# Sums of squares of the attention output: VectorE block transposes, group sums and one narrow matmul in place of eight one-column matmuls

## The chip, the cores and the metric

The kernel runs on one core of one Trainium2 chip. The metric is the device time of one execution in microseconds (us), lower is better. The kernel before took 738.35 us (median of 3 runs, 736.9 to 741.98).

## The reference, cut to what matters

One "macaron" block over x of 1024 tokens by 256 channels in float32: half a mixture-of-experts FFN, attention with 16 heads of dimension 128, half the same FFN again. Every addition is to x. The attention, which is where the change lies:

```python
q = (x @ Wq).reshape(B, T, H, D)          # T = 1024, H = 16, D = 128
k = (x @ Wk).reshape(B, T, H, D)
v = (x @ Wv).reshape(B, T, H, D)
q = rmsnorm(q, q_rms_w)
k = rmsnorm(k, k_rms_w)
...
scores = jnp.einsum('bthd,bshd->bhts', q, k) * scale + bias[None]
scores = jnp.where(causal[None, None], scores, -jnp.inf)
attn = jax.nn.softmax(scores, axis=-1)
y = jnp.einsum('bhts,bshd->bhtd', attn, v)
y = rmsnorm(y, subln_w)                    # y / sqrt(mean over the 128 of y*y + eps) * w
y = y.transpose(0, 2, 1, 3).reshape(B, T, H * D)
return y @ Wproj
```

The change concerns the sum of y*y over the 128 head dimensions, which the last rmsnorm needs for each head and token.

## The kernel before, in words

All engines run programs written out by hand, with semaphores between them. TensorE (`pe`) multiplies, ScalarE (`act`) copies out of PSUM, squares and takes exponentials, VectorE (`dve`) makes low parts, row minima, sums and additions, GpSimd (`pool`) squares and scales q and k and splits weights, SyncE (`sp`) loads weights by DMA. A float32 product is made of three reduced-precision products: a value is kept as a high part (`_hi`, a ScalarE copy) and a low part (`_lo`, a VectorE subtraction).

The program is: FFN 0, then the heads (`run_heads`, one `body(i, it, par)` for each i from -1 to 16), then FFN 1. The `body` of each engine walks t from 0 to 7, one block of 128 tokens (a row of the causal score matrix) after the other. In body i three heads are under way at once: head n = i+1 has its q, k and v projected (`project_qkv`, two blocks in each of t = 0 to 3; ScalarE's `qkv_row` empties the bank) and its first scores made, head i has its attention (`att`), and head i-1 (`prev`) has its last value products (t = 0 and 1), its norm and its output projection (`project_y`, t = 4 to 7). The flags `att, nxt, prev, after` say which of these exist; body 16 has only `prev`, and head 15 there is called `last_head`.

For one head and one block t the order of the attention is: `score` (TensorE), `bias_and_min` (VectorE, the custom instruction of L878, which adds the bias and takes the row's extreme into `neg_max`; semaphore `s_ttr`), `exp` (ScalarE, L594), `transpose_p` (TensorE, L1119), `pt_hi` (ScalarE, L607), `pt_lo` (VectorE, L889), `values` (TensorE, L1141). TensorE's `score(t)` waits for `s_ttr` of block t-1, since the scores share one pair of PSUM banks.

The attention output of a head stands transposed in PSUM, 128 head dimensions on the partitions and 1024 tokens in two banks of 512 (`Y_BANK`, half 0 and half 1). What follows for each half:

- ScalarE, `y_hi` (L623): copies it, times the norm's weight, to `yT_hi` (L626), then squares it to `ysq` (L629). Half 0 is done in body i at t = 7, half 1 in the next body at the end of t = 2, behind `qkv_row` of rows 4 and 5, `exp` of block 4 and `qk_rsqrt`.
- VectorE, `y_lo` (L905): waits for both and makes `yT_lo` (L909).
- TensorE, `sum_squares` (L1147), at the end of t = 3: for each of the 8 token blocks a float32 matmul whose stationary operand is a 128x128 block of `ysq` and whose moving operand is one column of ones. The result is one column of 128 sums, with tokens on the partitions.
- VectorE, `y_norm` (L912): `y_e`, then `y_t` = sums / 128 + `y_e` (L920); ScalarE `y_rsqrt` makes `y_f` of it (L633, L635); VectorE `add_projection` (L933) adds the projection times `y_f` to x. TensorE's `transpose_half` at t = 4 waits for `y_t` (`s_yt`), since it writes the bank in which the sums stand.

For the last head the two halves are summed apart, half 0 at t = 2 and half 1 at t = 3. At the start, VectorE goes from `ffn(0)` straight to `norm_stats(3)` (L716), `normalise(3)` (L732) and `stream_lo(3)` of the second half of x.

## Time and profile before

| | |
|---|---|
| median of 3 runs | 738.35 us (736.9 to 741.98) |
| the profiled execution | 739.14 us |
| its span in the trace | 737.4 us |
| TensorE busy | 693.9 us (94% of the span), mean granted clock 0.981 |
| VectorE busy | 466.8 us (63%) |
| ScalarE busy | 457.8 us (62%) |
| GpSimd busy | 300.8 us (41%) |

The page gives the engines' busy time, the span in slices, the chain of work that ended last, and the costliest groups of instructions. Times in it are those of one execution on the chip. "PE" is TensorE's matmuls, "PEld" its loads of stationary operands, which overlap the matmuls. The time between the span and the device time, 1.74 us, lies around the profiled program.

### The profile page before, as it was taken

What the parts mean: (1) busy time and instruction counts of PE and PEld (TensorE: products, weight loads), DVE (VectorE), ACT (ScalarE), POOL (GpSimd) and SP (SyncE); (2) the same over time, 40 slices, a digit from 0 to 9 for tenths busy, and PEclk for the clock granted to TensorE, in tenths of its full rate; (3) what the DMA queues carried; (4) which work ended last, traced back from release to release, by engine and by line L of the source; (5) the groups of instructions that cost most, each with busy time, mean ns of one, the idle gap of its engine ahead of it and who ended that gap; (6) DMA issues with size and microseconds to landing.
All of it is one profiled execution on the core that took longest, in us unless ns stands there. A gap on an engine that the chain in (4) does not pass through costs nothing.

```text
span 737.4 us, 13942 instructions
## 1 busy us (share of the span) xinstructions
PE 693.9 (94%) x4690; PEld 649.2 (88%) x4690; DVE 466.8 (63%) x1116; ACT 457.8 (62%) x1022; POOL 300.8 (41%) x193
## 2 busy tenths in 40 slices
PE   3899977999999999999999999999999999879996
PEld 2688866989999999999999999999999998758885
DVE  6745563567584856758485675848567586676454
ACT  5434445767676776767677676767767675454342
POOL 3355425444453443445344354534435330203442
PEclk9999987999999999999999999999999999989999
DMA  6182000000000000000000000000000000106510
GB/s 195 63 240 88 1 1 21 2 22 19 19 23 7 23 7 21 11 25 21 7 21 7 21 8 28 21 7 21 7 0 7 8 1 1 45 1 166 146 34 30
DMA packets 18321, 25.81 MB, mean 35 GB/s; under 512 B 2704, under 2 KB 10096, under 8 KB 18288
## 3 DMA queue, kind: packets, MB, share of 16 engines
q1 hardware_dynamic: 18288, 25.38, 11.9%
q8 instruction: 19, 0.31, 0.2%
q14 instruction: 14, 0.11, 0.1%
HBM read 24.26 MB, written 1.11 MB: 34 GB/s over the span
## 4 chain that ended last, share of the span: by engine, by line
PE 84%; DVE 7%; ACT 5%; issue 2%; POOL 1%; DMA 0%; DVEq 0%; ACTq 0%; POOLq 0%
PE ps L1109 18%; PE ps L1141 14%; PE ps L1090 13%; PE ps L1023 12%; PE ps L1119 8%; PE ps L1056 6%; PE ps L1183 5%; PE ps L1164 4%; PE ps L1155 3%; DVE srow L732 1%; DVE bn L716 1%; PE ps L1002 1%; DVE pT_lo L889 1%; DVE x L933 1%; ACT srow L594 1%
## 5 line engine op out<-in xcount | busy, mean ns | idle before, releaser
L889 DVE TENSOR_TENSOR pT_lo<-ps,pT_hi 128x512 fp32r<-128x512 f32 (+1 forms) x192 | 101.8, 552 | 94.8 <-ACT pT_hi L607 94.8
L423 POOL TENSOR_TENSOR sq<-qkv 128x1024 f32<-128x1024 f32 x32 | 60.7, 1896 | 167.0 <-ACT qkv L601 167.0
L594 ACT ACTIVATE srow<-srow,neg_max 128x128 f32<-128x128 f32 (+7 forms) x128 | 98.9, 773 | 32.4 <-DVE neg_max L878 32.2
L601 ACT ACTIVATE qkv<-ps 128x384 f32<-128x384 f32 x128 | 62.5, 489 | 89.9 <-PE ps L1109 88.0
L1090 PE MATMUL ps<-kT,qT_hi 128*128 128x512 f32 (+3 forms) x384 | 110.2, 368 | 4.0 <-DVE qT_lo L894 2.8
L878 DVE CUSTOM_DVE_ANT_0 srow<-ps,alibi 128x128 f32<-128x128 f32 (+7 forms) x128 | 96.3, 753 | 5.3 <-issue 5.1
L607 ACT ACTIVATE pT_hi<-ps 128x512 fp32r<-128x512 f32 (+1 forms) x192 | 86.5, 485 | 11.5 <-PE ps L1119 10.7
L429 POOL TENSOR_TENSOR qkv<-qkv,qk_r 128x1024 f32<-128x1024 f32 x32 | 60.8, 1900 | 78.1 <-ACT qk_r L621 78.1
L1141 PE MATMUL ps<-pT_hi,v_hi 128*128 128x256 f32 x320 | 90.3, 282 | 1.5 <-DVE pT_lo L889 1.5
L1109 PE MATMUL ps<-w_hi,xT_hi 128*128 128x384 f32 x256 | 90.2, 352 | 1.4 <-DVE xT_lo L740 1.4
L1141 PE MATMUL ps<-pT_lo,v_hi 128*128 128x256 f32 x320 | 90.2, 282 | 0.0
L1141 PE MATMUL ps<-pT_hi,v_lo 128*128 128x256 f32 x320 | 90.0, 281 | 0.0
L1109 PE MATMUL ps<-w_lo,xT_hi 128*128 128x384 f32 x256 | 87.3, 341 | 0.0
L1109 PE MATMUL ps<-w_hi,xT_lo 128*128 128x384 f32 x256 | 87.0, 340 | 0.0
L1119 PE MATMUL ps<-ident,srow 128*128 128x128 f32 x576 | 85.7, 276 | 0.5 <-DVE pT_lo L889 0.4
L550 ACT ACTIVATE qkv<-ps 128x512 f32<-128x512 f32 x52 | 30.6, 598 | 70.0 <-PE ps L1023 70.0
L1090 PEld LDWEIGHTS ps<-kT,qT_hi 128*128 128x128 f32 x384 | 63.5, 192 | 11.1 <-DVE qT_lo L894 3.6
L755 DVE TENSOR_TENSOR srow<-ps,qkv 128x512 f32<-128x512 f32 x52 | 35.7, 691 | 55.1 <-ACT qkv L550 41.6
L1119 PEld LDWEIGHTS ps<-ident,srow 128*128 128x128 f32 x576 | 67.2, 143 | 2.9 <-issue 0.7
L1090 PE MATMUL ps<-kT,qT_lo 128*128 128x512 f32 (+1 forms) x192 | 66.9, 349 | 0.0
L1141 PEld LDWEIGHTS ps<-pT_hi,v_hi 128*128 128x128 f32 x320 | 61.2, 191 | 1.8 <-DVE pT_lo L889 1.7
L1141 PEld LDWEIGHTS ps<-pT_lo,v_hi 128*128 128x128 f32 x320 | 61.3, 192 | 0.0
(144 smaller groups left out, 1724.1 us busy)
## 6 DMA issues: line engine op xcount, KB each, us to landing
raw<-w_qkv SPq DMA_DIRECT2D x16, 384.0 KB, 3.0
raw<-w_proj SPq DMA_DIRECT2D x16, 128.0 KB, 2.0
qT_hi<-cw_dram SPq DMA_DIRECT2D x8, 256.0 KB, 5.8
qT_lo<-cw_dram SPq DMA_DIRECT2D x8, 224.0 KB, 4.6
raw<-w_down SPq DMA_DIRECT2D x2, 768.0 KB, 6.5
x<-x_in SPq DMA_DIRECT2D x2, 512.0 KB, 4.0
qT_lo<-cw_dram SPq DMA_DIRECT2D x8, 128.0 KB, 4.4
qT_lo<-cw_dram SPq DMA_DIRECT2D x4, 256.0 KB, 3.9
```

The lines of the kernel that those rows point to most:

```text
L423: pool.tensor_tensor(sq[:, :, :], qk, qk, ALU.mult).then_inc(s_sq, 1)
L429: pool.tensor_tensor(qk, qk, r, ALU.mult).then_inc(s_qkn, 1)
L594: act.activation(row, row, ACT.Exp, bias=neg_max[:, par, t:t + 1], scale=-1.0, accum_out=row_sum[:, par, t:t + 1]).then_inc(s_exp, 1)
L601: act.activation(qkv[:, tb, :], ps[:, M_BANK + tb % 2, 0:3 * D], ACT.Copy).then_inc(s_row, 1)
L607: act.activation(pair_part(pT_hi, t, b0, nb), chunk_bank(t, c, nb), ACT.Copy).then_inc(s_pthi, 1)
L878: dve.tensor_tensor_reduce(out=srow[:, P * ROW_AT[t]:P * ROW_AT[t] + k], in0=scores[:, 0:k], in1=alibi[:, par, T - k:T], scale=1.0, scalar ...
L889: dve.tensor_tensor(pair_part(pT_lo, t, b0, nb), chunk_bank(t, c, nb), pair_part(pT_hi, t, b0, nb).bitcast(F32), ALU.subtract).then_inc(s_ ...
L1023: last = pe.matmul(ps[:, bank, :], weights[:, c, jt * P:(jt + 1) * P], part[:, c, half * HT:(half + 1) * HT], start=n == 0, stop=n == 3)
L1090: last = pe.matmul(scores[:, k], a[:, par, q], b[:, par, k], start=n == 0, stop=n == 2)
L1109: last = pe.matmul(ps[:, M_BANK + tb % 2, 0:3 * D], a[:, c, tb * P:(tb + 1) * P], b[:, c, :], start=m == 0, stop=m == last_of)
L1119: last = pe.transpose(ps[:, PT_BANK + (FIRST[t] + c) % 2, b * P:(b + 1) * P], srow[:, (ROW_AT[t] + b0 + b) * P:(ROW_AT[t] + b0 + b + 1) * ...
L1141: last = pe.matmul(out_, a[:, par, s, :], b[:, PAIR_AT[u] + s, first:], start=s == 0 and m == 0, stop=s == blocks - 1 and m == 2, skip_gro ...
```

## The change

The kernel gets three buffers, `ysqT`, `folded` and `regroup`, and two constants made once on VectorE between `ffn(0)` and `norm_stats(3)`: `fold_ident` (128x32, four identities of 32 below each other) and `regroup` (four copies of it side by side, 128x128).

For each half of 512 tokens VectorE now runs `fold_squares`: it transposes `ysq` in blocks of 32 by 32 (`dve.transpose`, 128x512), after which each partition holds 16 groups of 32 elements, a group being 32 head dimensions of one token; it then sums each group (128x16 out of 128x512, into `folded`). The sums of the four groups of 32 partitions for one token still have to be added: TensorE does this with one matmul with `regroup` as the stationary and the 32 columns of `folded` as the moving operand (16 columns at a time for the last head). The result stands on all four strips of 32 partitions, of which `y_norm` picks the right one for each strip, with four instructions of 32 partitions for the former one or two of 128.

ScalarE squares before it copies in `y_hi`, and half 1 is done right behind `pt_hi` of block 2, ahead of `qkv_row` of row 4. The square waits for the fold of the same half of the head before (`s_fold`) instead of its sums (`s_yss`). `fold_squares` of half 0 stands at the end of VectorE's t = 0, that of half 1 at t = 2 ahead of `y_lo`. `sum_squares` on TensorE waits for `s_fold`.

```diff
--- before.py
+++ after.py
@@ -102,6 +102,12 @@
         yT_hi = sb("yT_hi", [P, T], F32R)
         yT_lo = sb("yT_lo", [P, T], F32R)
         ysq = sb("ysq", [P, T])
+        FOLD = 32
+        CELLS = P // FOLD
+        ysqT = sb("ysqT", [P, HT])
+        folded = sb("folded", [P, T // FOLD])
+        fold_ident = sb("fold_ident", [P, FOLD])
+        regroup = sb("regroup", [P, CELLS, FOLD])
         up_a = sb("up_a", [P, CC, JPAD], F32R)
         up_b = sb("up_b", [P, CC, JPAD], F32R)
         down = kT[:, :, :, :].rearrange("p a b t -> p (a b t)")[:, 0:JT * C].rearrange("p (t c) -> p t c", t=JT)
@@ -141,7 +147,6 @@
         y_t = sb("y_t", [P, TB])
         y_ln = sb("y_ln", [P, TB])
         y_f = sb("y_f", [P, TB])
-        ones = sb("ones", [P, 1])
         neg_max = sb("neg_max", [P, 2, TB])
         row_sum = sb("row_sum", [P, 2, TB])
         q_w_sb = sb("q_w_sb", [P, 1])
@@ -170,9 +175,10 @@
         A_BANKS, B_BANKS, G_BANK, ACC_BANK = (0, 1, 4), (2, 3, 5), 6, 6
         scores = ps[:, 0:2, :].rearrange("p a t -> p (a t)")
 
-        def y_sums(last_head, half):
-
-            return ps[:, half if last_head else X_BANK[0], half * HB:(half + 1) * HB]
+        def y_sums(last_head, halves):
+
+            cells = slice(halves[0] * HB * CELLS, (halves[-1] + 1) * HB * CELLS)
+            return ps[:, halves[0] if last_head else X_BANK[0], cells]
 
 
 
@@ -206,6 +212,7 @@
         s_gw, s_qs, s_lg1, s_cast_b1 = sem("s_gw"), sem("s_qs"), sem("s_lg1"), sem("s_cast_b1")
         s_bn, s_mv, s_xn, s_xTlo = sem("s_bn"), sem("s_mv"), sem("s_xn"), sem("s_xTlo")
         s_nm = sem("s_nm")
+        s_tsq, s_fold, s_regroup = sem("s_tsq"), sem("s_fold"), sem("s_regroup")
         s_rt_dve = sem("s_rt_dve")
         s_m, s_h, s_hlo, s_acc = sem("s_m"), sem("s_h"), sem("s_hlo"), sem("s_acc")
         s_ttr, s_ptlo, s_qkss, s_xlo = sem("s_ttr"), sem("s_ptlo"), sem("s_qkss"), sem("s_xlo")
@@ -383,7 +390,6 @@
                                pattern=[[-1, P]], channel_multiplier=1).then_inc(s_const, 1)
             pool.memset(epst[:, :], EPS).then_inc(s_const, 1)
             pool.memset(slope_step[:, :], SLOPE_STEP)
-            pool.memset(ones[:, :], 1.0)
 
             pool.memset(lower[:, :, :], 1.0).then_inc(s_zeroed, 1)
             pool.wait_ge(s_zeroed, 2)
@@ -622,11 +628,11 @@
 
             def y_hi(h, half):
                 act.wait_ge(s_pv, 2 * h + half + 1)
+                need(act, s_fold, 2 * (h - 1) + half + 1)
+                act.activation(ysq[:, half_columns(half)], ps[:, Y_BANK[half], :], ACT.Square).then_inc(s_ysq, 1)
                 need(act, s_pj, 4 * (h - 1) + 2 * half + 2)
                 act.activation(yT_hi[:, half_columns(half)], ps[:, Y_BANK[half], :], ACT.Copy, scale=y_scale[:, :])\
                     .then_inc(s_yhi, 1)
-                need(act, s_yss, h)
-                act.activation(ysq[:, half_columns(half)], ps[:, Y_BANK[half], :], ACT.Square).then_inc(s_ysq, 1)
 
             def y_rsqrt(h, part, blocks):
                 act.wait_ge(s_yt, h + part + 1)
@@ -648,6 +654,8 @@
                         qk_rsqrt(n, 0)
                     if att:
                         pt_hi(i, t)
+                    if prev and t == 2:
+                        y_hi(i - 1, 1)
                     if nxt and t < HB:
                         qkv_row(n, 2 * t)
                     if att and t < 2:
@@ -680,8 +688,6 @@
                         act.activation(wp_hi[:, :], wpraw[:, 1 - par, :], ACT.Copy).then_inc(s_wphi, 1)
                     if nxt and att and t == 2:
                         qk_rsqrt(n, 0)
-                    if prev and t == 2:
-                        y_hi(i - 1, 1)
                     if prev and att and t == 3:
                         y_rsqrt(i - 1, 0, slice(0, TB))
                     if prev and not att and t in (2, 3):
@@ -859,6 +865,11 @@
             dve.wait_ge(s_in_b, 16)
             dve.tensor_copy(up_b[:, 1, 0:J], stage_b[:, 1, :]).then_inc(s_cast_b1, 1)
             ffn(0)
+            dve.tensor_reduce(fold_ident[:, :], ident[:, :].rearrange("p (a k) -> p k a", k=FOLD), AX_X, ALU.add)\
+                .then_inc(s_regroup, 1)
+            dve.wait_ge(s_regroup, 1)
+            dve.tensor_copy(regroup[:, :, :], fold_ident[:, :].unsqueeze(1).to_broadcast([P, CELLS, FOLD]))\
+                .then_inc(s_regroup, 1)
             dve.wait_ge(s_acc, 4)
             norm_stats(3)
             normalise(3)
@@ -909,6 +920,15 @@
                 dve.scalar_tensor_tensor(yT_lo[dst], ps[:, Y_BANK[half], :], y_scale[:, :], yT_hi[dst].bitcast(F32),
                                          ALU.mult, ALU.subtract).then_inc(s_ylo, 1)
 
+            def fold_squares(h, half):
+
+                dve.wait_ge(s_ysq, 2 * h + half + 1)
+                dve.transpose(ysqT[:, :], ysq[:, half_columns(half)]).then_inc(s_tsq, 1)
+                dve.wait_ge(s_tsq, 2 * h + half + 1)
+                cells = slice(half * HB * CELLS, (half + 1) * HB * CELLS)
+                dve.tensor_reduce(folded[:, cells], ysqT[:, :].rearrange("p (j k) -> p j k", k=FOLD), AX_X, ALU.add)\
+                    .then_inc(s_fold, 1)
+
             def y_norm(h, par, part, halves, last_head):
 
                 if part == 0:
@@ -916,9 +936,12 @@
                     dve.scalar_tensor_tensor(y_e[:, :], sums, EPS, sums, ALU.mult, ALU.mult).then_inc(s_ye, 1)
                 dve.wait_ge(s_yss, h + part + 1)
                 dve.wait_ge(s_ye, h + 1)
-                for half in halves:
-                    last = dve.scalar_tensor_tensor(y_t[:, half_blocks(half)], y_sums(last_head, half), 1.0 / D,
-                                                    y_e[:, half_blocks(half)], ALU.mult, ALU.add)
+                blocks = slice(halves[0] * HB, (halves[-1] + 1) * HB)
+                cells = y_sums(last_head, halves).rearrange("p (b j) -> p b j", j=CELLS)
+                for j in range(CELLS):
+                    rows = slice(j * FOLD, (j + 1) * FOLD)
+                    last = dve.scalar_tensor_tensor(y_t[rows, blocks], cells[rows, :, j], 1.0 / D, y_e[rows, blocks],
+                                                    ALU.mult, ALU.add)
                 last.then_inc(s_yt, 1)
 
             def add_projection(h, u, last_head):
@@ -963,7 +986,10 @@
                         qk_sum(n, 0)
                     if prev and not att and t == 2:
                         y_norm(i - 1, 1 - par, 0, (0,), True)
+                    if prev and t == 0:
+                        fold_squares(i - 1, 0)
                     if prev and t == 2:
+                        fold_squares(i - 1, 1)
                         y_lo(i - 1, 1)
                     if prev and att and t == 3:
                         y_norm(i - 1, 1 - par, 0, (0, 1), False)
@@ -1144,18 +1170,14 @@
                 if u % 2 and part:
                     last.then_inc(s_pv, 1)
 
-            def sum_squares(h, half, last_head):
-
-                if last_head:
-                    pe.wait_ge(s_ysq, 2 * h + half + 1)
-                else:
+            def sum_squares(h, last_head, halves=(0, 1)):
+
+                if not last_head:
                     pe.wait_ge(s_ylo, 2 * (h + 1))
-                for b in range(HB):
-                    tb = half * HB + b
-                    last = pe.matmul(y_sums(last_head, half)[:, b:b + 1], ysq[:, tb * P:(tb + 1) * P], ones[:, :],
-                                     start=True, stop=True)
-                if half or last_head:
-                    last.then_inc(s_yss, 1)
+                pe.wait_ge(s_fold, 2 * h + halves[-1] + 1)
+                cells = slice(halves[0] * HB * CELLS, (halves[-1] + 1) * HB * CELLS)
+                pe.matmul(y_sums(last_head, halves), regroup[:, :, :].rearrange("p a k -> p (a k)"), folded[:, cells], start=True,
+                          stop=True).then_inc(s_yss, 1)
 
             def transpose_half(use, half, ready, count, blocks):
                 pe.wait_ge(ready, count)
@@ -1207,7 +1229,8 @@
                     if nxt and t == 7:
                         score(n, 1 - par, 1)
                     if prev and not att and t == 2:
-                        sum_squares(i - 1, 0, True)
+                        pe.wait_ge(s_regroup, 2)
+                        sum_squares(i - 1, True, (0,))
                     if prev:
                         for q in projections_at(att, t):
                             project_y(i - 1, q, TB * n + 7 if nxt else TB * H - 1 if att else None)
@@ -1220,8 +1243,9 @@
                     if nxt and t < HB:
                         project_qkv(n, 2 * t + 1)
                     if prev and t == 3:
-                        for half in ((0, 1) if att else (1,)):
-                            sum_squares(i - 1, half, not att)
+                        if isinstance(i, int) and i == 1:
+                            pe.wait_ge(s_regroup, 2)
+                        sum_squares(i - 1, not att, (0, 1) if att else (1,))
 
             run_heads(pe, body)
             transpose_stream(4)
```

## Rows read from the trace of the kernel before

**Rows 1.** Chain that ended last: start, us, what; the first and last of fourteen.
```profile
171.01 1.68 PE ps L1155 x16
...
592.01 1.68 PE ps L1155 x16
```

**Rows 2.** Windows: length, busy us (x) PE PEld DVE ACT POOL, clock, DMA, GB/s.
```profile
397.45:429.84 32.39, 32.39 (x238) 31.32 (x237) 21.60 (x56) 23.07 (x53) 14.39 (x8) 1.00 0.05 16
```

**Rows 3.** Timeline of TensorE, one head: start, us, what, [idle before].
```profile
365.12 1.84 PE L1155 MATMUL ps<-ones,ysq 128*128 128x1 f32 x16
366.82 0.74 PE L1119 MATMUL ps<-ident,srow 128*128 128x128 f32 x5
...
368.63 0.60 PE L1164 MATMUL ps<-ident,qkv 128*128 128x128 f32 x4
...
371.07 0.71 PE L1090 MATMUL ps<-kT,qT_hi 128*128 128x512 f32 x2
```

**Rows 4.** The line of the sums: duration ns min/median/max, first and last start.
```profile
L1155 PEld LDWEIGHTS ps<-ones,ysq x256: 186/192/192, 170.7 to 641.5; 128*128 128x128 f32 x128
L1155 PE MATMUL ps<-ones,ysq x256: 167/250/271, 170.9 to 641.5; 128*128 128x1 f32 x128
```

**Rows 5.** Timeline of ScalarE in the same head.
```profile
359.96 0.49 ACT L601 ACTIVATE qkv<-ps 128x384 f32<-128x384 f32 x1 [1.22 <-PE ps L1109]
...
362.25 0.69 ACT L626 ACTIVATE yT_hi<-ps,y_scale 128x512 fp32r<-128x512 f32 x1
362.84 0.59 ACT L629 ACTIVATE ysq<-ps 128x512 f32<-128x512 f32 x1
...
367.62 0.75 ACT L607 ACTIVATE pT_hi<-ps 128x512 fp32r<-128x512 f32 x2
```

**Rows 6.** Timeline of VectorE in the same head.
```profile
353.50 0.42 DVE L889 TENSOR_TENSOR pT_lo<-ps,pT_hi 128x256 fp32r<-128x256 f32 x1 [1.71 <-ACT pT_hi L607]
...
360.14 1.22 DVE L902 TENSOR_REDUCE qk_ss<-sq 128x8 f32<-128x1024 f32 x1
363.53 0.75 DVE L909 SCALAR_TENSOR_TENSOR yT_lo<-ps,y_scale,yT_hi 128x512 fp32r<-128x512 f32 x1 [2.16 <-ACT ysq L629]
...
364.80 0.95 DVE L878 CUSTOM_DVE_ANT_0 srow<-ps,alibi 128x768 f32<-128x768 f32 x1
...
367.00 0.23 DVE L920 SCALAR_TENSOR_TENSOR y_t<-ps,y_e 128x4 f32<-128x4 f32 x2 [1.16 <-PE ps L1155]
...
369.04 1.09 DVE L878 CUSTOM_DVE_ANT_0 srow<-ps,alibi 128x896 f32<-128x896 f32 x1
```

**Rows 7.** VectorE groups by form: xcount | busy us, mean ns | idle.
```profile
L809 DVE TENSOR_TENSOR ysq<-ysq 128x512 f32<-128x512 f32 x2 | 1.4, 692 | 0.1
...
L811 DVE TENSOR_REDUCE r_d<-ysq 128x64 f32<-128x512 f32 x2 | 1.3, 674 | 0.0
...
L785 DVE RECIPROCAL r_rd<-r_d 128x64 f32<-128x64 f32 x2 | 1.1, 552 | 0.1
```

**Rows 8.** The line of y_t: duration ns min/median/max, first and last start.
```profile
L920 DVE SCALAR_TENSOR_TENSOR y_t<-ps,y_e x32: 149/156/163, 172.7 to 642.1; 128x4 f32<-128x4 f32 x32
```

**Rows 9.** Timeline of body 15, in which no next head is projected.
```profile
617.58 0.75 DVE L909 SCALAR_TENSOR_TENSOR yT_lo<-ps,y_scale,yT_hi 128x512 fp32r<-128x512 f32 x1 [2.12 <-ACT ysq L629]
...
618.39 1.95 PE L1155 MATMUL ps<-ones,ysq 128*128 128x1 f32 x16 [1.27 <-DVE yT_lo L909]
```

**Rows 10.** Windows of body 15, columns as in rows 2.
```profile
620.50:625.50 5.00, 5.00 (x29) 4.85 (x27) 2.96 (x9) 2.47 (x8) 0.00 (x0) 0.66 0.00 0
```

**Rows 11.** Timeline of the end of the attention (body 16).
```profile
639.20 0.59 ACT L629 ACTIVATE ysq<-ps 128x512 f32<-128x512 f32 x1
...
639.90 0.75 DVE L909 SCALAR_TENSOR_TENSOR yT_lo<-ps,y_scale,yT_hi 128x512 fp32r<-128x512 f32 x1 [0.29 <-ACT ysq L629]
...
642.25 1.41 DVE L716 BATCH_NORM_STATS2 bn<-x 128x6 f32<-128x256 f32 x4
```

**Rows 12.** Timeline of VectorE between FFN 0 and the attention.
```profile
103.87 1.41 DVE L716 BATCH_NORM_STATS2 bn<-x 128x6 f32<-128x256 f32 x4
```

## The prediction

> **What bounds the kernel now.** I read the chain that ended last first: the sums of squares (L1155) stand in it once in every head, the first fourteen times with 1.68 us of TensorE and its weight loads [rows 1]. Then the windows: in one period of 32.39 us TensorE is busy for all 32.39, at full clock, while VectorE has 21.60 and ScalarE 23.07 of work [rows 2]. So in the heads the time is TensorE's own work, and what is taken from it is gained as long as no other engine becomes late. Then TensorE's timeline at the sums, to see the room that the eight products really take: L1155 starts at 365.12 and the next transposes at 366.82 [rows 3], so 1.70 us, 0.2125 us for each product. The 1.84 us of that row are longer only because the last matmul's modelled end overlaps. One such matmul has a single moving column and yet takes 0.25 us, behind a load of 0.19 us [rows 4]: what is paid is the float32 weight load and its passes, eight times. Last I read VectorE and ScalarE around the same moment, for the slack that the change must fit into [rows 5, 6].
>
> **TensorE, the term that pays.** Eight loads and matmuls of one column become one load and one matmul of 32 columns. No float32 product of two full operands with 32 columns is in the trace. From below its room is 0.21 us, that of a one-column product if the load sets the pace [rows 3]; from above 0.44 us, load and matmul end to end (0.19 + 0.25) [rows 4]. I take 0.25, near the low end, since the one-column products already ran load under matmul. That is 1.70 - 0.25 = 1.45 us for a head, for the fourteen heads whose sums are made in the full bodies: 14 x 1.45 = 20.3 us (17.6 to 20.9 at the bounds).
>
> The Trainium skill (TensorE: Matmul & The Clock Gate, section "Back-to-back issue gap") puts all free sizes from 1 to 64 columns at about the same 60 cycles, by which 32 columns cost no more than one. The rows have only the one-column case; by the page the room would be 0.21 and the term 14 x 1.49 = 20.9 us.
>
> **VectorE, what is added.** A fold is a block transpose 128x512 and a sum of 32-element groups over 128x512. The sum has a row, 674 ns for a reduction of 512 elements [rows 7]. The transpose has none. From below: 0.42, the row of half as many elements (pT_lo, 128x256) [rows 6], which is what two elements at a time would give. From above: the slowest form per element here is the reciprocal, 552 ns for 64 elements; in proportion to 512 elements with nothing taken off it would be 4.4 us [rows 7]. I take 0.69, the row of the plain 128x512 instruction from SBUF to SBUF [rows 7], since a transposed write is still one element out for one in. With 0.03 between the two a fold is 1.4 us, 2.8 us for a head, plus four strips of y_t at 0.156 [rows 8] for the 0.23 of before, so 0.4. VectorE goes from 21.6 to about 24.8 us in a period of about 30.9: it is not full. What counts is where each piece falls.
>
> - Half 0 goes into the end of t = 0, where VectorE sat idle for 1.71 us before pT_lo at 353.50 [rows 6]. 1.4 us fits, with 0.3 over. Late next would be pT_lo of block 1.
> - Half 1 stands between the reduction of L902, which ends at 361.36, and y_lo, which starts at 363.53 after 2.16 us of waiting for ScalarE's square [rows 6]. The fold runs from 361.3 to 362.7. y_lo then starts at 362.65 and not at 363.53, if the square is ready. So this fold costs nothing either, and everything behind it on VectorE moves forward by 0.88: the bias and minimum of block 5 from 364.80 to 363.9 [rows 6].
>
> **ScalarE, what is moved.** Square (0.59) and copy (0.69) of half 1 stood at 362.25 and 362.84. They now go in front of the qkv copy at 359.96, before which ScalarE was idle for 1.22 us [rows 5]. Issued back to back the two take 1.19 (362.25 to 362.84, and 0.6 more). They fill that gap and delay nothing by more than 0.05. The square is ready at about 359.3, two us before the fold asks for it. No DMA is moved; behind the moved pair are only ScalarE's own copies. The new wait of the square, for the fold a head earlier, has long been met.
>
> **Does TensorE find its inputs 1.45 us earlier?** After the sums it reaches the transposes of block 4 at 365.37, score(6) 0.5 later at 365.87, the transposes of q and k that need y_t at 367.18 (368.63 before), and score(7) at 369.62 (371.07 before) [rows 3].
> - score(6) needs the minimum of block 5: 363.9 + 0.95 + 0.1 = 364.95. Slack 0.9.
> - y_t: matmul at 365.12, with 0.3 and a handover of 0.15 VectorE starts it at 365.57; four strips of 0.156, should they not overlap, end at 366.2. Slack 1.0.
> - score(7) needs the minimum of block 6, which stands behind exp of block 5, a qkv copy, y_ln, y_f and pT_hi. Before, pT_hi started at 367.62 [rows 5] and the minimum was done at 369.04 + 1.09 + 0.1 = 370.2 [rows 6], 2.6 later. Now exp starts at 364.95, and with y_t at 366.2 pT_hi starts at about 366.7, so the minimum is there at 369.25. Slack 0.4, the smallest that I find. If the covers were gone, 1.4 us for each fold is 2.8 us a head, more than the gain.
>
> **Ends of the attention.** Body 15 has no next head to fill TensorE. There it waited 1.27 us for y_lo before the sums [rows 9]. y_lo itself waited 2.12 us for ScalarE's square, which is now early, but the two folds take 2.8 us of VectorE ahead of it. I expect the sums to start about where they did, and of the shorter sums' 1.45 some 0.95 to be left, because score(6) then waits for the minimum of block 5. Bounds: 0 and 1.45. In the same body the granted clock falls to 0.66 over 5 us [rows 10], a stretch that mixes the two levels of 2.4 and 1.2 GHz, so about 1.7 us are lost (5 x 0.34); TensorE had idled 1.27 us two microseconds before. If the fall goes away this comes on top; I leave it out of the sum and keep it for the range. In body 16 the fold and y_lo are on the path: the square is done at 639.2 instead of 639.79 [rows 11], the fold ends at 640.7 and y_lo starts at 640.62 instead of 639.90, 0.7 later; the second y_t has four strips and not one, 0.2. VectorE's statistics at 642.25 [rows 11], behind both, come 0.9 later (0.7 to 1.5).
>
> **Start.** The two instructions that make the constants stand right ahead of the statistics at 103.87 [rows 12], and that is the path into the first head. From the two reductions (674 ns for 512 elements [rows 7], 1.22 us for 1024 [rows 6]: 1.06 ns an element) 128 elements take 0.27 each, so 0.5 us (0.3 to 0.7) lost.
>
> **Sum.** 20.3 + 0.95 - 0.9 - 0.5 = 19.85 us. The profiled execution took 739.14 us, so 719.3; it lies 0.8 above the median of the runs shown, and from 738.35 the sum gives 718.5.
>
> **The rivals.**
> - *VectorE gives part of it back.* The slack before score(7) is 0.4 us. If the transpose takes 1.4 us, twice my value, the fold of half 1 and all behind it is 0.7 later, 0.3 of it beyond the slack, in each of 14 heads: 4.3 us back, 722.8. At 2 us it is 0.91 a head, 12.7 us back, 731. For it: no row of a transpose, and the smallest slack is 0.4. Against: VectorE would still idle some 6 us in a period (30.9 less 24.8).
> - *It ends slower: the block transpose is a slow form.* The place is the fold of half 1, in front of y_lo. With t the transpose, the lateness beyond the slack is t - 0.69 - 0.4, and the gain is gone at t = 0.69 + 0.4 + 1.45 = 2.54 us. At 3.5 us, under the bound of the reciprocal, it is 2.41 late: 718.5 + 14 x 2.41 = 752, and about 3 more for the fold on the path in body 16, 755. For it: one form here takes 8.6 ns an element. Against: every other 512-element form lies near 0.69.
> - *TensorE gains nothing.* If the 32 columns of a full float32 product cost like several loads, or another engine's wait fills the place of the sums, the time is that of before plus the ends, 739. For it: only that a busy TensorE hides the slack of others. Against: two of the inputs have 0.9 us and more.
> - *The clock fall of body 15 goes too*: 716.8, inside the forecast.
>
> **How the numbers follow.** Forecast 0.80 (with the clock fall gone or not); part given back 0.13; slower 0.03; no gain 0.04. The predicted time is 718.5. The terms' bounds give 715.3 (20.9 + 1.45 + 1.7 - 0.7 - 0.3 = 23.05) to 723 (17.6 + 0 - 1.5 - 0.7 = 15.4). The first rival reaches from 722 to 731; I take in its first part: 715 to 724. About 1% is what a measurement of this kernel can tell from no change. Faster by over 1%, below 731: 0.80 and nearly all of 0.13, 0.92. Within 1%: 0.05. Slower: 0.03.
>
> **What would show it.** The period between two sums of a head, 32.39 before, should be 30.9 to 31.0, with TensorE still without idle time. The matmul of the sums and the start of the next transposes should be 0.21 to 0.3 apart. The fold of half 0 should end before pT_hi of block 1 is ready, that of half 1 should be followed by y_lo at once, and VectorE's idle time of 2.16 in front of y_lo should be gone. ScalarE's square and copy should fill the 1.22 us ahead of the qkv copy of row 4. A wait of TensorE for neg_max at score(6) or score(7) would show the first rival; a transpose above 1.1 us makes it likely. The statistics after FFN 0 should come 0.5 us later. Wrong it would be if TensorE idles in each head, above all with a fall of the granted clock behind it.

## The result, and the profile after

The changed kernel took 717.54 us (median of 4 runs, 714.65 to 720.11) beside 738.5 us (4 runs) for the kernel before: a ratio of 0.9701, with a 95% interval of 0.9669 to 0.9733. It is 21.0 us faster, where 718.5 had been forecast. The profiled execution took 715.06 us, its span 713.1 us.

The busy time of the engines, from the page of the profile after:

```profile
PE 669.5 (94%) x4468; PEld 623.4 (87%) x4468; DVE 514.9 (72%) x1218; ACT 456.3 (64%) x1022; POOL 300.4 (42%) x192
```

TensorE lost 24.4 us of work and VectorE gained 48.1; the span fell by 24.3. So the kernel is still bound by TensorE, and VectorE, which took on more work, stays off the critical path in the heads.

The timeline of TensorE at the sums of one head after (start, us, what, idle before); it answers to [rows 3]:

```profile
353.36 0.34 PE L1135 MATMUL ps<-w_hi,xT_lo 128*128 128x384 f32 x1
353.53 0.30 PE L1179 MATMUL ps<-folded,regroup 128*128 128x32 f32 x2
353.67 0.74 PE L1145 MATMUL ps<-ident,srow 128*128 128x128 f32 x5
354.17 0.71 PE L1116 MATMUL ps<-kT,qT_hi 128*128 128x512 f32 x2
```

From the start of the sums to the start of the next transposes it is 0.14 us, not 1.70. The one float32 matmul of the program is two records here, as the eight of before were 16. The sums of the fourteen full bodies now start between 168.63 and 569.34: 13 periods in 400.71 us, 30.82 each, against 421.0 us and 32.38 before. The difference, 1.56 us, is exactly 1.70 - 0.14, and TensorE has no idle time in them.

VectorE in the same head; it answers to [rows 6]:

```profile
340.06 0.70 DVE L926 STREAM_TRANSPOSE ysqT<-ysq 128x512 f32<-128x512 f32 x1
340.79 0.69 DVE L929 TENSOR_REDUCE folded<-ysqT 128x16 f32<-128x512 f32 x1
341.91 0.43 DVE L900 TENSOR_TENSOR pT_lo<-ps,pT_hi 128x256 fp32r<-128x256 f32 x1 [0.44 <-ACT pT_hi L613]
...
348.56 1.22 DVE L913 TENSOR_REDUCE qk_ss<-sq 128x8 f32<-128x1024 f32 x1
349.69 0.70 DVE L926 STREAM_TRANSPOSE ysqT<-ysq 128x512 f32<-128x512 f32 x1
350.43 0.69 DVE L929 TENSOR_REDUCE folded<-ysqT 128x16 f32<-128x512 f32 x1
351.03 0.74 DVE L920 SCALAR_TENSOR_TENSOR yT_lo<-ps,y_scale,yT_hi 128x512 fp32r<-128x512 f32 x1
...
353.18 0.08 DVE L889 DVE_READ_ACCUMULATOR2_ANT neg_max<- 128x1 f32 x1
...
353.87 0.69 DVE L943 SCALAR_TENSOR_TENSOR y_t<-ps,y_e 32x8 f32<-32x8 f32 x4 [0.54 <-PE ps L1179]
...
357.40 0.08 DVE L889 DVE_READ_ACCUMULATOR2_ANT neg_max<- 128x1 f32 x1
```

The transpose takes 0.70 us, the group sums 0.69. The fold of half 0 lies in the gap in front of pT_lo, of whose 1.71 us 0.44 are left. The fold of half 1 follows the reduction at once, and y_lo follows it with no wait; its 2.16 us of waiting are gone. The minimum of block 5 is out at 353.26, 0.91 ahead of score(6) at 354.17. The minimum of block 6 is out at 357.48.

TensorE at score(7) in the same head:

```profile
357.92 0.71 PE L1116 MATMUL ps<-kT,qT_hi 128*128 128x512 f32 x2
```

It starts 0.44 us after that minimum is out: the smaller of the two slacks.

ScalarE in the same head; it answers to [rows 5]:

```profile
347.04 0.60 ACT L632 ACTIVATE ysq<-ps 128x512 f32<-128x512 f32 x1
347.52 0.70 ACT L634 ACTIVATE yT_hi<-ps,y_scale 128x512 fp32r<-128x512 f32 x1
348.38 0.49 ACT L607 ACTIVATE qkv<-ps 128x384 f32<-128x384 f32 x1 [0.15 <-PE ps L1135]
```

Square and copy fill the 1.22 us in front of the qkv copy down to 0.15.

Where the 24.3 us of span went, stretch by stretch, from the starts in both traces:

| stretch | before | after | difference |
|---|---|---|---|
| start to the last addition of FFN 0 (not touched) | 102.54 | 100.00 | -2.54 |
| last addition to the statistics | 1.33 | 1.76 | +0.43 |
| statistics to the first sums | 66.98 | 66.87 | -0.11 |
| 13 periods | 421.00 | 400.71 | -20.29 |
| last full body's sums to the last value products | 43.65 | 39.80 | -3.85 |
| those to the statistics of FFN 1 | 6.75 | 8.37 | +1.62 |
| the rest | 95.15 | 95.59 | +0.44 |

The fifth row holds the fourteenth 1.56 us; the other 2.29 are body 15. The first row is no part of the change: from 22.5 us to the last addition of FFN 0 the mean granted clock was 0.96 before and 1.00 after, and the changed kernel in another execution, at 0.96 again, took 102.81 us to that addition. The windows of the two traces over body 15, before:

```profile
621.00:626.00 5.00, 5.00 (x26) 4.84 (x25) 2.86 (x7) 2.41 (x6) 0.00 (x0) 0.66 0.00 0
```

and after:

```profile
596.00:601.00 5.00, 4.74 (x32) 4.19 (x31) 3.05 (x9) 3.16 (x10) 0.00 (x0) 1.00 0.01 3
601.00:606.00 5.00, 4.93 (x43) 4.73 (x42) 3.84 (x9) 2.61 (x6) 0.00 (x0) 1.00 0.00 0
```

The fall of the granted clock to 0.66 is not there in the profile after. What it cost can be read from a run further down, the kernel before with 32 columns of ones, whose profile holds no fall in body 15. The same stretch, from the last full body's sums to the last value products, first in the kernel before, then in that run:

```profile
591.85:635.50 43.65, 40.26 (x297) 37.72 (x296) 31.17 (x81) 27.25 (x62) 7.94 (x6) 0.96 0.01 1
591.00:633.15 42.15, 38.76 (x298) 36.24 (x297) 30.90 (x81) 27.13 (x62) 7.94 (x6) 1.00 0.01 1
```

So 1.50 of the 2.29 us are the clock and 0.79 the change. Without what the clock did, the change gained 20.29 + 1.56 + 0.79 - 0.43 - 1.62 = 20.6 us of the 24.3.

### The profile page after: what moved, and what is told of

Its sections match the earlier page's. It is cut to its first block, busy times and chain, and to the rows that moved or that the text cites. A ratio compares the mean times of both kernels' runs of the same rounds, so it can differ in the third digit from the quotient of the medians.

```text
span 713.1 us, 13639 instructions
## 1 busy us (share of the span) xinstructions
PE 669.5 (94%) x4468; PEld 623.4 (87%) x4468; DVE 514.9 (72%) x1218; ACT 456.3 (64%) x1022; POOL 300.4 (42%) x192
## 4 chain that ended last, share of the span: by engine, by line
PE 81%; DVE 8%; ACT 5%; issue 3%; DMA 1%; POOL 1%; DVEq 0%; SPq 0%; ACTq 0%; POOLq 0%
PE ps L1135 19%; PE ps L1167 14%; PE ps L1116 13%; PE ps L1049 11%; PE ps L1145 8%; PE ps L1082 6%; PE ps L1205 5%; PE ps L1186 4%; DVE pT_lo L900 1%; DVE srow L738 1%; DVE x L956 1%; DVE bn L722 1%; PE ps L1037 1%; ACT srow L600 1%; DMA qT_hi<-cw_dram 1%
```

## The experiments

The theory was: the time of a head is TensorE's own work, the whole gain is the 1.56 us of weight loads and matmuls taken from it, and it is collected in full only because ScalarE's pair and VectorE's folds stay within slacks of 0.9 and 0.44 us. The rivals: the place of the ScalarE pair does not matter; idle VectorE time takes up anything; the columns of a product cost. "Period" is the time from the sums of one full body to the next, read in the trace of each run.

### ScalarE's pair back at its old place

```diff
@@ scalar, body
                         pt_hi(i, t)
-                    if prev and t == 2:
-                        y_hi(i - 1, 1)
...
                         qk_rsqrt(n, 0)
+                    if prev and t == 2:
+                        y_hi(i - 1, 1)
```

> The changed kernel with one part undone: ScalarE squares and copies half 1 at its old place, behind the copy of qkv row 5 and qk_rsqrt at the end of t = 2. Theory (slack on VectorE behind the fold decides): the square is then ready about 1.5 us later than VectorE comes free, fold, y_lo and pT_lo of block 3 move back by that, the minimum of block 5 is about 1.65 us later than in the changed kernel and passes its slack of 0.9 before score(6); the period of a head grows from 30.82 to about 31.6 to 32.0 us, most of the gain given back (about 728 to 735 us in all). Rival (TensorE's shorter work is all that matters, the place of the ScalarE pair does not): period 30.82, total as the changed kernel, 715 to 720.

Measured: 738.27 us (10 runs), 0.9982 of before, interval 0.9953 to 1.001: no difference from the kernel before. The period is 32.04 us. VectorE in this run:

```profile
360.44 1.22 DVE L913 TENSOR_REDUCE qk_ss<-sq 128x8 f32<-128x1024 f32 x1
363.17 0.71 DVE L926 STREAM_TRANSPOSE ysqT<-ysq 128x512 f32<-128x512 f32 x1 [1.51 <-ACT ysq L632]
...
366.66 0.08 DVE L889 DVE_READ_ACCUMULATOR2_ANT neg_max<- 128x1 f32 x1
```

and TensorE:

```profile
366.80 0.73 PE L1116 MATMUL ps<-kT,qT_hi 128*128 128x512 f32 x2 [0.49 <-DVE neg_max L889]
371.00 0.73 PE L1116 MATMUL ps<-kT,qT_hi 128*128 128x512 f32 x2 [0.18 <-DVE neg_max L889]
```

VectorE waits 1.51 us for the square, the minimum of block 5 comes that much later, and TensorE waits at score(6) and again at score(7). The period lies just above what I had expected (31.6 to 32.0), the total further above (728 to 735): 1.22 us are lost in each head (17 us), and body 15, from the last full body's sums to its own, takes 27.36 us, 2.8 more than in the changed kernel. The first rival fell. The heads still gain 0.34 us each, 4.5 us over the 13 periods, and the profile loses them again: 0.44 by the constants, 1.62 in body 16, and 2.15 between the statistics and the first sums, which is not the change but the clock (69.13 us at a mean granted clock of 0.88, against 66.98 at 0.92 before; the changed kernel has had both, 66.87 at 0.92 and 69.18 at 0.88). So without the move of ScalarE's pair the other part of the change keeps 0.34 of its 1.56 us in a head, too little to show in the total.

### ScalarE's pair moved, and nothing else

The same two hunks the other way round, on the kernel before (copy first, then square, eight one-column matmuls).

> The kernel before with one part of the change alone: ScalarE's copy and square of half 1 moved to right behind pT_hi of block 2, sums still by eight one-column matmuls. Theory: TensorE is full in the heads, so an earlier input gives nothing there: period 32.38 us as before; only body 15, where TensorE waited 1.27 us for y_lo, can gain, at most about 1.3 us (and the clock fall behind it, about 1.7). Total 735 to 738.5. Rival (the move itself is part of the gain in each head): period below 32.3.

Measured: 737.49 us (10 runs), ratio 0.9974, interval 0.9945 to 1.0002. The period is 32.38, as before. Body 15, from the last full body's sums to its own, takes 25.08 us instead of 26.54: TensorE no longer waits there for y_lo. Alone the move gains nothing in the heads; there it is the condition for the other part, not a part of the gain.

### One and two more transposes in the fold of half 1

```diff
+        ysqT_0 = sb("ysqT_0", [P, HT])      # and ysqT_1 for two
...
                 dve.wait_ge(s_ysq, 2 * h + half + 1)
+                for spare in (ysqT_0, ) if half else ():
+                    dve.transpose(spare[:, :], ysq[:, half_columns(half)])
```

> The changed kernel with one more block transpose (into a spare buffer) in the fold of half 1 of each head: about 0.62 to 0.70 us more of VectorE between the reduction of q and k and y_lo. Theory (smallest slack 0.44 us, before score(7)): 0.2 to 0.3 us of it come through in each head, period 31.0 to 31.15, TensorE waits for neg_max at score(7); total about 3 to 4 us above the changed kernel. Rival (VectorE has 6 us of idle time in a period, so it does not matter): period 30.82.

> As before with two more transposes in the fold of half 1: about 1.3 us more. Theory: all beyond the slack of 0.44 us comes through one for one, so 0.85 to 0.95 us in each head, period 31.7; more than half of the 1.56 us gained is given back. Rival (idle VectorE time absorbs it): 30.82.

Measured: with one more, 722.24 us (2 runs) and a period of 30.99; with two more, 732.92 us (8 runs, ratio 0.9911, interval 0.9884 to 0.9938) and a period of 31.59. VectorE with two more:

```profile
358.56 1.29 DVE L929 STREAM_TRANSPOSE ysqT<-ysq 128x512 f32<-128x512 f32 x2
359.77 0.67 DVE L930 STREAM_TRANSPOSE ysqT<-ysq 128x512 f32<-128x512 f32 x1
360.48 0.69 DVE L933 TENSOR_REDUCE folded<-ysqT 128x16 f32<-128x512 f32 x1
...
363.22 0.08 DVE L891 DVE_READ_ACCUMULATOR2_ANT neg_max<- 128x1 f32 x1
```

and TensorE:

```profile
363.36 0.73 PE L1120 MATMUL ps<-kT,qT_hi 128*128 128x512 f32 x2
...
367.56 0.73 PE L1120 MATMUL ps<-kT,qT_hi 128*128 128x512 f32 x2 [0.18 <-DVE neg_max L891]
```

A further transpose occupies 0.59 to 0.61 us when another follows. The first costs 30.99 - 30.82 = 0.17 us of period (0.19 against the 30.80 of the changed kernel's second profile, further down), the second 0.60. So 0.40 to 0.44 of the first was free, which agrees with the 0.44 us of slack read from the trace, and everything beyond comes through one for one. The period 30.99 lay at the lower edge of what I had expected; 31.59 was 0.1 under it, since I had taken a transpose for 0.65. The rival (idle VectorE time absorbs it) fell: VectorE is busy for 24.48 us of a period of 30.84 in the changed kernel, and the 6 us in which it idles do not help. With one more transpose the trace shows no idle time of TensorE in a head although 0.17 us is lost. I read this as a wait so short that it hides under the modelled end of the matmul ahead of it; only the period shows it.

### Four matmuls of the sums instead of one

```diff
-                pe.matmul(y_sums(last_head, halves), regroup..., folded[:, cells], start=True,
-                          stop=True).then_inc(s_yss, 1)
+                for _ in range(4):
+                    last = pe.matmul(y_sums(last_head, halves), regroup..., folded[:, cells], start=True, stop=True)
+                last.then_inc(s_yss, 1)
```

> The changed kernel with the matmul of the sums made four times instead of once, for the price of one float32 product of 32 columns in a row of such products. Theory (the first product took only 0.14 us since its load ran under the long matmul ahead; in a row each costs the 0.2125 us of the one-column products, set by the weight loads): three more cost 0.64 us, period 31.46 us. Rival 1 (each costs 0.14): 31.24. Rival 2 (the 32 columns cost four passes of their own on top): above 31.6. The inputs of score(6) and score(7) have their slack, and it only grows.

Measured: 728.59 us (2 runs), period 31.47. TensorE:

```profile
331.19 0.97 PE L1180 MATMUL ps<-folded,regroup 128*128 128x32 f32 x8
332.00 0.75 PE L1145 MATMUL ps<-ident,srow 128*128 128x128 f32 x5
```

The four take 0.81 us, 0.14 for one and 0.22 for each further one, so the period grows by 0.65. The theory held: in a row each further product costs what the one-column products did, and the first costs less. The kernel before shows the same once its records are taken one by one: its second product starts 0.14 us after its first (365.12 and 365.26), the others 0.223 apart, and 0.14 + 7 x 0.223 is the 1.70 us of the eight.

### 32 columns of ones in the kernel before

```diff
-        ones = sb("ones", [P, 1])
+        ones = sb("ones", [P, 32])
...
-                    last = pe.matmul(y_sums(last_head, half)[:, b:b + 1], ysq[:, tb * P:(tb + 1) * P], ones[:, :],
+                    last = pe.matmul(y_sums(last_head, half)[:, b * 32:(b + 1) * 32], ysq[:, tb * P:(tb + 1) * P], ones[:, :],
```

> The kernel before with 32 columns of ones as the moving operand of each of the eight matmuls of a head instead of one column (the sums then stand 32 times; y_t reads every 32nd column). Theory (the weight load sets the pace, columns up to 32 are free): 1.70 us for the eight as before, period 32.38 us. 
Measured: 739.33 us (8 runs), ratio 1.0017, interval 0.9988 to 1.0046. TensorE:

```profile
364.31 1.87 PE L1156 MATMUL ps<-ones,ysq 128*128 128x32 f32 x16
366.01 0.75 PE L1120 MATMUL ps<-ident,srow 128*128 128x128 f32 x5
```

1.70 us for the eight, as with one column [rows 3], and a period of 32.38. The 31 further columns cost nothing. So what the eight cost was their number and not their columns. How much of it is the load of the stationary operand and how much a fixed price of the product itself, no run separates, for here each product has its own load.

### The two ends

The constants are made inside FFN 0, ahead of `add_half(1)`, where VectorE waits for the down projection:

```diff
@@ vector, ffn
+                if f == 0:
+                    dve.tensor_reduce(fold_ident...)
+                    dve.wait_ge(s_regroup, 1)
+                    dve.tensor_copy(regroup...)
                 add_half(1)
```

> The changed kernel with only the two constants moved, into FFN 0 where VectorE waits for the down projection. Theory: from the last addition of FFN 0 to the statistics 1.3 us instead of 1.8, so 0.45 us gained, less than the scatter of the total (717 to 719 us); periods 30.8 unchanged. Rival (the constants are hidden where they stand, since the first head waits for GpSimd anyway): the time from that addition to the first scores unchanged.

Then also the last head (next, the last two) is summed in the old way, by one-column matmuls with no fold:

```diff
+        def folds(h):
+            return not isinstance(h, int) or h < 15      # 14 for the last two
...
-                    if prev and t == 0:
+                    if prev and t == 0 and folds(i - 1):
                         fold_squares(i - 1, 0)
                     if prev and t == 2:
-                        fold_squares(i - 1, 1)
+                        if folds(i - 1):
+                            fold_squares(i - 1, 1)
```

with the loop of L1153 and the single y_t of L920 kept for those heads.

> The changed kernel with the constants made inside FFN 0, where VectorE waits for the down projection, and the last head alone summed as before, by one-column matmuls, with no fold. Theory (the fold and the strips of y_t are on the path in body 16, 1.6 us; the constants ahead of the statistics cost 0.4 to 0.5 us): from the end of the last values to the statistics of FFN 1 about 3.9 instead of 5.5 us, and 0.5 us gained at the start; total 1.5 to 2.1 us under the changed kernel. Rival (another chain, ScalarE's y_hi and the projections, ends at about the same time): under 0.7 us.

> As last_by_columns, and the head before the last is summed as before too. In body 15 TensorE waits for VectorE, so eight one-column matmuls (1.70 us) for the two folds (2.8 us of VectorE) may pay. Theory A (VectorE is the bound there): body 15 is 0.3 to 1.0 us shorter than in last_by_columns. Theory B (TensorE's 1.56 us more decides, as score(6) needs its inputs at the same time): 0.3 to 1.5 us longer.

Beside the last two the changed kernel ran again (the row with the constants hidden stands against other runs of the kernel before):

> The changed kernel as it is, on the same chip as the next three. Period of a head 30.82 us; from the last full head's sums to the statistics of FFN 1 (569.34 to 617.51) 48.2 us. Total 715 to 720, about 0.970 of before. If the scatter between 715 and 720 comes from the clock in FFN 0 and not from the heads, the periods are the same whichever the total is.

| kernel | us (runs) | ratio to before | interval | period | body 15 | body 16 |
|---|---|---|---|---|---|---|
| changed, again | 718.62 (6) | 0.9697 | 0.9662 to 0.9732 | 30.80 | 39.79 | 8.39 |
| constants hidden | 716.72 (4) | 0.9722 | 0.9695 to 0.9748 | 30.80 | 39.77 | 8.37 |
| and last head by columns | 713.89 (6) | 0.9645 | 0.961 to 0.968 | 30.79 | 39.76 | 6.67 |
| and last two by columns | 715.16 (6) | 0.9654 | 0.9621 to 0.9688 | 30.80 | 38.93 | 6.66 |

(Body 15: from the last full body's sums to the value products that wait for pT_lo. Body 16: from those to the statistics of FFN 1.)

The constants: with them hidden the last addition of FFN 0 and the statistics are 1.32 us apart (100.21 and 101.53) instead of 1.76. The 0.44 us are as expected and drown in the scatter of the total, whose intervals overlap. Not all of them reach the first head: from the last addition of FFN 0 to the first sums it is 68.63 us in the changed kernel, 68.37 with the constants hidden and 68.31 in the kernel before, all three at a mean granted clock of 0.92 from the statistics to the first sums. So the constants cost 0.26 to 0.32 us there.

The last head: body 16 is 1.7 us shorter, 6.67 as before the change. The whole is 4.7 us under the changed kernel in the same job, more than the 1.5 to 2.1 expected and than the 2.1 that the two stretches explain. Of the two profiled executions, the changed one took 69.18 us from the statistics to the first sums and this one 66.96, and there the windows show the granted clock at the lower level for longer. Another 1.06 us lie in FFN 0 (102.81 against 101.75 to its last addition). The changed kernel, from 126 to 134 us:

```profile
126.00:130.00 4.00, 3.17 (x12) 2.66 (x11) 0.06 (x2) 1.13 (x3) 2.15 (x2) 0.50 0.05 21
130.00:134.00 4.00, 4.00 (x14) 3.61 (x14) 1.87 (x5) 1.45 (x5) 0.00 (x0) 0.55 0.01 4
```

In its first profile (713.1 us of span) the same stretch of the same program had 1.00:

```profile
126.00:130.00 4.00, 4.00 (x27) 3.80 (x26) 1.80 (x5) 2.72 (x7) 0.00 (x0) 1.00 0.02 4
130.00:134.00 4.00, 3.81 (x24) 3.41 (x24) 2.70 (x6) 2.23 (x7) 1.90 (x1) 1.00 0.01 4
```

So the changed kernel itself scatters by some 2 us there. Whether the combined version avoids the longer fall or only met it less often in six runs was not settled. The intervals of its ratio (0.961 to 0.968) and of the changed kernel's (0.9662 to 0.9732) still overlap a little; in this job their runs do not (712.7 to 716.0 against 716.6 to 720.0). Its median is the lowest of all versions, but not apart from the next one, whose runs are 713.4 to 716.2.

The last two heads: body 15 is 0.83 us shorter than with the fold, so VectorE is the bound there and not TensorE (theory A), while the changed kernel's own body 15 differs by 0.01 us between its two profiles; but the total of 715.16 does not show it.

## Why the prediction was right, and where a term was off

- **What bounds the kernel.** TensorE, in every head, with its sums on the chain. Shown: its work fell by 1.56 us in a head and the period by the same.
- **TensorE's term.** Forecast 1.45 us in a head, 20.3 in all; measured 1.56 and 21.8. The room of the new matmul was put at 0.25 us, with a lower bound of 0.21; it is 0.14, below my bound. The bound was the average of eight in a row, and that holds only in a row: the four-fold run shows 0.14 for the first and 0.22 for each further one, and so do the single records of the eight in the kernel before. The step that was wrong is the reading of 1.70 / 8 as the least that one product can take. The Trainium skill (TensorE: Matmul & The Clock Gate, "Back-to-back issue gap") puts 1 to 64 columns at one price, about 60 cycles. The run with 32 columns of ones agrees on the columns, 1.70 us as with one column. On the price itself it does not: the float32 products here took 0.14 us for the first and 0.22 for each further one.
- **VectorE's fold.** Forecast 0.69 for the transpose and 1.4 for the fold; measured 0.70 and 0.69, 1.34 from the fold's start to y_lo's. Both folds fell where they were placed, with no wait.
- **The slacks.** Forecast 0.9 before score(6) and 0.4 before score(7); measured 0.91 and 0.44. The extra transposes confirm the second within 0.04 us, and that the rest comes through in full. The first rival's mechanism was therefore right: with transposes of 1.3 us in all the kernel took 722.2, where 722.8 stood for 1.4. That is 3.6 us above the 718.62 of the changed kernel in its later runs. 2.4 of them are the heads (14 x 0.17), where the rival's formula gives 14 x (0.6 - 0.4) = 2.8; the rest, which it did not count, lies in body 15 (0.6 more than a head's share) and body 16 (0.6).
- **ScalarE's move.** Forecast as costless, shown. That nearly the whole gain hangs on it was not said as such in the prediction; the late version shows it.
- **Start.** Forecast 0.5, measured 0.43 at the statistics; at the first sums 0.32 are left.
- **Body 15.** Forecast 0.95 gained; 2.29 us were gained in the profile, of which 1.50 are the fall of the granted clock that is gone after (forecast at about 1.7, left out of the sum and kept for the range) and 0.79 the change. So the term was near, but its parts were not: the sums were to start where they did, and they start 0.45 us earlier (26.54 - 1.56 - 24.53); behind them 0.95 were to be left, and 0.34 are. That the total of the two is near the forecast is luck. The sums waited 0.39 us for y_lo and score(6) 0.49 for the minimum of block 5, as described. The clock is not explained: the run with 32 columns of ones had the same wait ahead of its sums (1.26 us) and TensorE as busy there as before (2.73 of 4 us in both), and no fall behind it. With the ScalarE move alone, and no fall either, the stretch takes 40.66 us, 1.49 less than the 42.15 above; so in this one body the folds give back part of what the move alone would gain.
- **Body 16, the term that was mis-sized.** Forecast 0.9 lost, measured 1.62. The step that failed: "the second y_t has four strips and not one, 0.2", and the first y_t was taken to be done before the square. The four strips take 0.67 us each time, with no overlap, against 0.16 for the one instruction before; the prediction itself had put four strips without overlap at 4 x 0.156 in the heads, and used 0.2 here. The first set runs from 612.41 to 613.08 and holds up the fold, which starts at 613.12, though the square was done at 612.83: y_lo is 1.04 us later and not 0.7. The second puts the statistics back by 0.58 (0.69 us behind its start, 0.11 before).

The last head in the profile after (VectorE):

```profile
612.41 0.67 DVE L943 SCALAR_TENSOR_TENSOR y_t<-ps,y_e 32x4 f32<-32x4 f32 x4 [1.13 <-PE ps L1179]
613.12 0.71 DVE L926 STREAM_TRANSPOSE ysqT<-ysq 128x512 f32<-128x512 f32 x1
613.86 0.69 DVE L929 TENSOR_REDUCE folded<-ysqT 128x16 f32<-128x512 f32 x1
614.58 0.75 DVE L920 SCALAR_TENSOR_TENSOR yT_lo<-ps,y_scale,yT_hi 128x512 fp32r<-128x512 f32 x1
...
616.82 0.66 DVE L943 SCALAR_TENSOR_TENSOR y_t<-ps,y_e 32x4 f32<-32x4 f32 x4
```

The misses pull opposite ways (1.5 more from TensorE, 0.7 less in body 16), so the 20.6 us of the stretches are near the 19.85 of the sum in part by luck, and the total came within 1 us of the forecast; its own scatter of 5 us hides both.

## What to carry to other kernels

Where one engine is full, its shorter work is worth exactly what it frees, but only if every input that it meets earlier has that much slack: list those inputs with their slacks before costing the change, for here a part that gains nothing in the heads alone (a square and a copy on ScalarE, 3.6 us earlier against the sums) decided between 1.56 and 0.34 us a head. Products of 1 to 32 columns were paid here by their number, each with its own stationary operand, and not by their columns, so it pays to have fewer of them, and another engine that still has gaps can fold the data into a few columns. Judge lateness by the period of the loop, not by the idle time that the trace prints, and leave the last pass of a loop in its old form where nothing covers the new work.

## What the runs showed of the hardware

- A float32 product with a 128x128 stationary operand takes 0.22 us behind another such product, with 1 or with 32 columns, and only 0.14 us when it is the first, behind a 128x384 product and ahead of a transpose or of another such product. In the last head, behind a 128x128 product and ahead of a 128x256 one, it takes 0.20 us with 16 columns (612.03 to 612.23). The trace has the first of its two loads start at 353.36, together with that last 128x384 product, and its matmul at 353.53. That it costs less because this load runs under the product ahead is my reading; no run tests it.
- The block transpose of 128x512 float32 on VectorE takes 0.70 us, as the other 128x512 float32 instruction from SBUF to SBUF in the rows does (0.692 us [rows 7]).
- Four instructions on 32 partitions each, 4 or 8 elements long, do not overlap: 0.66 to 0.69 us for four, where two on 128 partitions took 0.23 [rows 6]. One alone is 0.14 to 0.17 us.
- The same program has executions of 715 and of 720 us. In two profiled ones, the granted clock stood at the higher level in one and at the lower level in the other over the same eight microseconds of the first head, and from the statistics to the first sums they took 66.87 and 69.18 us; another 2.8 us lay in FFN 0 (mean granted clock 0.96 and 1.00). The periods of the heads are the same in both, 30.80 and 30.82.
- The same wait of TensorE in body 15 (1.26 and 1.27 us) was followed by a fall of the granted clock in one profile and by none in another, and the fall cost 1.50 us.
